# Next block's layer norm moved into the softmax units, with its transposes behind the second value bank

**Profile.** How to read it: one execution, slowest core, us unless ns; L and a number is a source line. 1 busy time by engine, 2 the same in 40 slices (tenths; PEclk the granted TensorE clock), 3 DMA queues, 4 the chain that set the end, 5 groups by cost and what they waited for, 6 DMA issues and landing times.

```text
span 453.9 us, 7222 instructions
## 1 busy us (share of the span) xinstructions
PE 412.9 (91%) x2546; PEld 356.2 (78%) x2546; DVE 364.0 (80%) x612; ACT 253.5 (56%) x433; POOL 216.4 (48%) x185
## 2 busy tenths in 40 slices
PE   7975979989998999989999899979999899999997
PEld 6863768769886888769887688868897698878977
DVE  4899598886998699985998879985899869875551
ACT  2793618852388335862388523873358633884270
POOL 3689326852098223952168520981239520781020
PEclk9998899989999999999999999998999999999999
DMA  5800010000100020000100010000200000000101
GB/s 125 254 1 1 1 46 2 0 1 30 65 0 2 1 69 23 0 0 23 46 23 0 0 63 29 0 0 0 69 23 0 0 23 5 19 1 1 46 1 46
DMA packets 13303, 11.85 MB, mean 26 GB/s; under 512 B 2739, under 2 KB 13031, under 8 KB 13287
## 3 DMA queue, kind: packets, MB, share of 16 engines
q1 hardware_dynamic: 12743, 11.60, 8.2%
q10 hardware_dynamic: 544, 0.03, 0.1%
HBM read 7.44 MB, written 4.19 MB: 26 GB/s over the span
## 4 chain that ended last, share of the span: by engine, by line
PE 44%; DVE 36%; issue 12%; ACT 5%; DMA 1%; POOL 1%; DVEq 0%; SPq 0%; ACTq 0%; POOLq 0%
PE g_ps L284 20%; PE s_ps L284 10%; DVE s_sub L671 6%; DVE smax L667 6%; PE t_ps L292 5%; DVE vy L614 4%; DVE st L600 3%; DVE qT L635 3%; PE s_ps L306 3%; PE t_ps L349 3%; DVE count L726 3%; PE t_ps L284 3%; DVE xn L622 2%; DVE x L719 2%; DVE y L612 2%
## 5 line engine op out<-in xcount | busy, mean ns | idle before, releaser
L824 POOL TENSOR_TENSOR hT<-h_f,hT 128x512 fp32r<-128x512 f32 x56 | 88.6, 1582 | 100.1 <-ACT h_f L509 98.1
L284 PE MATMUL g_ps<-x2nT,w 128*128 128x512 f32 x384 | 99.2, 395 | 0.8 <-DVE x2nT L628 0.8
L284 PEld LDWEIGHTS g_ps<-w,hT 128*128 128x128 f32 x672 | 81.4, 189 | 1.4
L284 PE MATMUL g_ps<-w,hT 128*128 128x256 f32 x672 | 82.0, 279 | 0.0
L284 PEld LDWEIGHTS g_ps<-x2nT,w 128*128 128x128 f32 x384 | 68.9, 188 | 13.9 <-ACT h_f L509 1.4
L284 PE MATMUL s_ps<-pT,v_cur 128*128 128x512 f32 x288 | 75.8, 421 | 0.0
L518 ACT ACTIVATE pT<-t_ps 128x640 fp32r<-128x640 f32 x60 | 42.3, 705 | 47.3 <-PE t_ps L349 46.2
L284 PEld LDWEIGHTS s_ps<-pT,v_cur 128*128 128x128 f32 x288 | 57.3, 203 | 11.9
L644 DVE TENSOR_TENSOR pT<-e_f,pT 128x640 fp32r<-128x640 f32 x43 | 58.2, 1355 | 7.4 <-ACT e_f L522 7.4
L667 DVE TENSOR_REDUCE smax<-s_ps 128x8 f32<-128x616 f32 x64 | 50.4, 788 | 4.5 <-PE s_ps L306 4.1
L671 DVE TENSOR_TENSOR s_sub<-s_ps,smax 128x616 f32<-128x616 f32 x64 | 50.8, 794 | 2.6
(11 more groups left out here) (89 smaller groups left out, 570.3 us busy)
## 6 DMA issues: line engine op xcount, KB each, us to landing
x_sb<-in_x_dram SPq DMA_DIRECT2D x7, 512.0 KB, 3.6
out_dram<-x2b SPq DMA_DIRECT2D x14, 256.0 KB, 2.1
w_raw<-in_L_ffn_W_dram SPq DMA_DIRECT2D x2, 1024.0 KB, 8.3
x_sb<-in_x_dram SPq DMA_DIRECT2D x2, 256.0 KB, 3.2
out_dram<-x2b SPq DMA_DIRECT2D x4, 128.0 KB, 1.7
ctx_sb<-in_ctx_dram SPq DMA_DIRECT2D x1, 308.0 KB
wq_raw<-in_L_xattn_Wq_dram SPq DMA_DIRECT2D x1, 256.0 KB, 5.7
wo_raw<-in_L_xattn_Wo_dram SPq DMA_DIRECT2D x1, 256.0 KB, 5.0
```

The lines of the kernel that those rows point to most:

```text
L284: last = nc.tensor.matmul(o, lhs(a, s), rhs(b, s), start=(j == 0), stop=(j == n - 1))
L824: nc.gpsimd.tensor_tensor(hT[:, LO, k, :], h_f[:, k % 2, :], f(hT[:, HI, k, :]), ALU.subtract).then_inc(h_lo, 1)
```

**Starting point.**

| what | value |
|---|---|
| median of 3 runs | 454.12 us (452.37 to 455.78) |
| span of the profiled execution | 453.9 us |
| PE busy | 412.9 us, 91% |
| DVE busy | 364.0 us, 80% |
| ACT busy | 253.5 us, 56% |
| POOL busy | 216.4 us, 48% |
| chain that ended last | PE 44%, DVE 36%, issue 12%, ACT 5% |

**Task.**

```python
def _layernorm(x, axis=-1, eps=1e-05):
    m = jnp.mean(x, axis=axis, keepdims=True)
    v = jnp.var(x, axis=axis, keepdims=True)
    return (x - m) / jnp.sqrt(v + eps)

# xattn(q, k, v)
    qh = (q @ Wq + bq).reshape(B, S, H, D_K).transpose(0, 2, 1, 3)
    kh = k @ Wk + bk
    vh = v @ Wv + bv
    scores = jnp.einsum('bhqd,bkd->bhqk', qh, kh) / jnp.sqrt(jnp.float32(D_K))
    p = jax.nn.softmax(scores, axis=-1)
    out = jnp.einsum('bhqk,bkd->bhqd', p, vh)
    return out.transpose(0, 2, 1, 3).reshape(B, S, H * D_K) @ Wo + bo
# ffn(h)
    return jax.nn.relu(h @ W1 + b1) @ W2 + b2

x = x + xattn(_layernorm(x, axis=-1), ctx, ctx, Wq, bq, Wk, bk, Wv, bv, Wo, bo)
x = x + ffn(_layernorm(x, axis=-1), W1, b1, W2, b2)
```

**Modification.** The statistics of the next block's rows are spread over units 1 and 2 (2 and 3 in the first step) and not 1, 2, 4 and 5 (all 7). The moments are made in unit 4, ACT takes its two small functions behind the hidden rows of unit 4, and DVE makes the normalised rows in unit 6, behind the subtraction of that unit and ahead of the maximum of unit 7. PE transposes them behind the second value bank in every step, once the last exponentials have left the bank. In each norm the negated mean and one of the four refinement instructions are gone: the mean is subtracted directly, and the correction is folded into the products (the two signs cancel: both factors are negative). POOL waits for the normalised rows ahead of the weights' low parts in the first step and ahead of the value rows in all. The dummy instruction in front of the second norm is a `memset` of one column and not a `tensor_scalar` of four.

```diff
-STAT_UNITS_0, STAT_UNITS = (7, 7, 7, 7), (1, 2, 4, 5)
+STAT_UNITS_0, STAT_UNITS = (2, 2, 3, 3), (1, 1, 2, 2)
+MOMENTS_UNIT, NORM_UNIT = 4, 6
...
         def rows_after(ffn):
-            return 2 if ffn else 1
+            return 1
...
                     if more and g == rows_after(ffn):
+                        eng.wait_ge(e_done, 8 * (i + 1))
                         transpose_rows(xn, xn_done, xnT_ps, i + 1)
...
             def inv_std(n, i):
-                eng.wait_ge(nmean_done[n], i + 1)
+                eng.wait_ge(aggr_done[n], 4 * (i + 1))
...
-                if more:
-                    inv_std(0, i + 1)
+                    if more and k == MOMENTS_UNIT:
+                        inv_std(0, i + 1)
...
                 for t in range(NT):
                     nc.vector.bn_aggr(mv[n][:, t, :], st[n][:, t, :]).then_inc(aggr_done[n], 1)
-                eng.wait_ge(aggr_done[n], 4 * (i + 1))
-                nc.vector.tensor_scalar(nmean[n][:, :], mv[n][:, :, 0], -1.0, None, ALU.mult).then_inc(nmean_done[n], 1)
 
             def normed(n, dst, src, done, i):
                 eng.wait_ge(rstd_done[n], i + 1)
-                nc.vector.tensor_tensor(y2[n][:, :], rstd[n][:, :], rstd[n][:, :], ALU.mult).then_inc(refined[n], 1)
-                eng.wait_ge(refined[n], 4 * i + 1)
+                nc.vector.scalar_tensor_tensor(y2[n][:, :], rstd[n][:, :], -0.5, rstd[n][:, :],
+                                               ALU.mult, ALU.mult).then_inc(refined[n], 1)
+                eng.wait_ge(refined[n], 3 * i + 1)
                 nc.vector.scalar_tensor_tensor(vy2[n][:, :], mv[n][:, :, 1], EPS, y2[n][:, :],
                                                ALU.add, ALU.mult).then_inc(refined[n], 1)
-                eng.wait_ge(refined[n], 4 * i + 2)
-                nc.vector.tensor_scalar(corr[n][:, :], vy2[n][:, :], -0.5, 1.5, ALU.mult, ALU.add).then_inc(refined[n], 1)
-                eng.wait_ge(refined[n], 4 * i + 3)
-                nc.vector.tensor_tensor(istd[n][:, :], rstd[n][:, :], corr[n][:, :], ALU.mult).then_inc(refined[n], 1)
-                eng.wait_ge(refined[n], 4 * i + 4)
+                eng.wait_ge(refined[n], 3 * i + 2)
+                nc.vector.scalar_tensor_tensor(istd[n][:, :], vy2[n][:, :], 1.5, rstd[n][:, :],
+                                               ALU.add, ALU.mult).then_inc(refined[n], 1)
+                eng.wait_ge(refined[n], 3 * i + 3)
                 for t in range(NT):
-                    nc.vector.tensor_scalar(dst[:, t, :], src[:, t, :], nmean[n][:, t:t + 1],
-                                            istd[n][:, t:t + 1], ALU.add, ALU.mult).then_inc(done, 1)
+                    nc.vector.tensor_scalar(dst[:, t, :], src[:, t, :], mv[n][:, t, 0:1],
+                                            istd[n][:, t:t + 1], ALU.subtract, ALU.mult).then_inc(done, 1)
...
-                    if more and k == 7:
+                    if more and k == MOMENTS_UNIT:
                         moments(0, i + 1)
+                    if more and k == NORM_UNIT:
+                        normed(0, xn, x_sb, xn_done, i + 1)
                 prob_low(i, UNITS - 2)
                 prob_low(i, UNITS - 1)
-                if more:
-                    normed(0, xn, x_sb, xn_done, i + 1)
...
-                nc.vector.tensor_scalar(count2[:, :], st[1][:, :, 0], 2.0, None, ALU.mult)
+                nc.vector.memset(held[:, :], 0.0)
...
                     keys(i + 1)
+                    eng.wait_ge(xn_done, 4 * (i + 2))
```

More of the change, by code:

```diff
@@ L123, in xattn_ffn @@
         mv = [sb(f"mv{n}", [P, NT, 2]) for n in (1, 2)]
-        nmean = [sb(f"nmean{n}", [P, NT]) for n in (1, 2)]
         lnv = [sb(f"lnv{n}", [P, NT]) for n in (1, 2)]
@@ L128, in xattn_ffn @@
         vy2 = [sb(f"vy2_{n}", [P, NT]) for n in (1, 2)]
-        corr = [sb(f"corr{n}", [P, NT]) for n in (1, 2)]
         istd = [sb(f"istd{n}", [P, NT]) for n in (1, 2)]
-        count2 = sb("count2", [P, NT])
+        held = sb("held", [P, 1])
         with ExitStack() as early:
@@ L172, in xattn_ffn @@
         aggr_done = [sem(f"aggr{n}_done") for n in (1, 2)]
-        nmean_done = [sem(f"nmean{n}_done") for n in (1, 2)]
         lnv_done = [sem(f"lnv{n}_done") for n in (1, 2)]
@@ L680, in step @@
                         maximum(i, k)
-                    if more and ffn and k == 7:
+                    if more and k == MOMENTS_UNIT:
                         eng.wait_ge(stats_done[0], 4 * (i + 2))
@@ L691, in step @@
                         stats(0, x_sb, i + 1, [t for t in range(NT) if stat_units[t] == k])
-                    if not ffn and k == 7:
-                        eng.wait_ge(stats_done[0], 4 * (i + 2))
-                    if more and k == 7:
+                    if more and k == MOMENTS_UNIT:
                         moments(0, i + 1)
+                    if more and k == NORM_UNIT:
+                        normed(0, xn, x_sb, xn_done, i + 1)
                 prob_low(i, UNITS - 2)
                 prob_low(i, UNITS - 1)
-                if more:
-                    normed(0, xn, x_sb, xn_done, i + 1)
                 for g in range(4):
```

**Outcome.** The kernel after took 464.6 us in the median of four runs (462.17 to 464.66), the kernel before 453.49 us in its four (452.37 to 455.78): a ratio of 1.02, with a 95% interval of 1.0147 to 1.0253. It is slower, by about 11 us. The spans of the two profiled executions differ by 8.7 us (453.9 and 462.6).

The account below looks back on a forecast made before the run. PE was taken to bound the kernel (412.9 of 453.9 us busy). 454 + 17 (middle steps) - 3 (second norm) - 3 (first step) = 465 us, range 450 to 476.

Parts of the forecast that it names:

- wait for xn and its transposes: PE's 1.93 us wait ahead of xn's transposes goes in six middle steps, worth about 12 us.
- the norm's DVE instructions wait for POOL's: In unit 6, seven DVE norm instructions meet three of POOL's: 4.5 us, rest 1.1; unit 7's subtraction about 4.7 us later.
- the delay reaches PE whole: Ahead of unit 7, PE already waits 0.59 us with nothing to put in between, so all 4.7 us reach it.
- the wait was priced as idle time alone: Middle steps: 4.7 - 1.93 = 2.8 us lost each, six times 17 us; no term for slower products behind the wait.
- the second norm gains only its two instructions: Second norm: two small DVE instructions of about 0.2 us go, PE awaits its end; about 3 us over the kernel.
- 3 us for the first step's xn: First step: four xn instructions took 5.13 us beside POOL's weights; 3 us credited there.
- The strongest way to the other side: Unit 6: DVE and POOL interleave unheld, norm costs DVE about 1.9 us, nearly all waits saved: about 441 us.

**Why the total came out as predicted, and three of its steps did not.**

**The main cause.** The change is slower because the norm of the next block, put ahead of the last unit's work on DVE, delays that unit by 4.2 us in each of six steps, and PE, standing still for 4.78 us, falls to 1.2 GHz (a granted clock of 0.50 in the next 4 us) for the products that follow. The shorter norms alone, without the move, brought the kernel from 454.2 to 439.5 us; the move then costs about 25 us, up to 464.6. With PE kept busy by unused small products through that wait, and the wait as long as ever, the kernel took 449.25 us, so that about 15 of those 25 us are the clock (13.5 us over the six middle steps of the traces). With POOL's work beside the norm nearly taken out in five steps it took 446.65 us.

One middle step, from the rows of the two traces, before against after (of before, a step in which the clock held):

| PE, one middle step | before | after | difference | predicted |
|---|---|---|---|---|
| wait ahead of unit 7's transposes | 0.59 | 4.78 | +4.19 | +4.7 |
| those transposes and the first 18 value products, start to start | 4.77 | 7.01 | +2.24 | 0 |
| wait for xn and its transposes | 1.93 + 1.16 | 0.79 | -2.30 | -1.93 |
| wait for xn2 and its transposes | 1.06 + 1.16 | 0.79 | -1.43 | about -0.4 |
| sum | | | +2.70 | +2.4 |

(4.77 is 0.52 us for the transposes and 18 of 27 parts of the 6.38 us that the three banks took.) Value products of the kernel before, in the timeline of PE: nine behind the wait for xn in a step in which the clock fell, then the 27 and the nine of the step in the table.

```profile
201.88 3.89 PE L284 MATMUL s_ps<-pT,v_cur 128*128 128x512 f32 x9
...
246.07 6.38 PE L284 MATMUL s_ps<-pT,v_cur 128*128 128x512 f32 x27
...
255.54 2.33 PE L284 MATMUL s_ps<-pT,v_cur 128*128 128x512 f32 x9
```

From one second-norm transpose to the next, five of the six middle steps last 54.6 to 54.7 us after; the same five last 52.1 us before where the clock held and 53.7 us where it fell after the wait for xn, so the loss is about 2.6 or 0.9 us (the first of the six, a shorter one, loses 1.7 us). The six middle steps lose 11.3 us together, the first step gains 2.3 us and the last 0.4 us, which makes 8.6 of the 8.7 us between the two profiled spans. The medians lie 11.1 us apart. In the runs of this case that list both, the time is 1.7 to 2.1 us above the span, so the profiled execution before, with a span of 453.9 us, took about 455.8 us (an estimate), the slowest of its four, while the one after took 464.65 us, near its median; that is the other 2.4 us. Why that execution before was a slow one is not shown.

Set against the shorter norms alone, the move adds 4.18 us of wait and 2.24 us of slow products to a step in which the clock held, and takes away 1.98 us at xn (1.61 + 1.16 to 0.79). These 4.4 us are the whole difference of the steps (50.2 to 54.6 us), so that nothing else in the move, such as the statistics made earlier, cost or gained much.

**Right in the main: the norm's DVE instructions wait for POOL's.** The prediction read this from rows of the kernel before, set the norm's seven instructions behind three of POOL's (4.5 us, and 1.1 us for the rest), and put the delay of unit 7 at 4.7 us: 5.6 us of norm less 0.9 us for the probabilities' low part behind it, which is no longer held. It was 4.2 us: the norm took 5.0 us, and that low part 0.81 us and not 1.65. One small instruction (0.55 us) and the four xn (4.11 us, 1.38 when free) were held by four POOL instructions, and the two other small ones met a gap of POOL's. With POOL's instructions cut to 16 columns the xn took 1.38 us and PE's wait fell from 4.78 to 2.03 us, so 2.75 us of it were the hold on the xn; the small instruction was still held there (0.54 us). The Trainium skill, in "GPSIMD Engine Reference", section 1, Specifications, gives VectorE and GpSimd a shared SBUF interface, with contention for DVE instructions that have two SBUF inputs or run in a two-port mode. The trace agrees for the small instructions with two SBUF tensors (held 0.55 us; 0.16 us free) and for the one with one tensor from PSUM (two in 1.53 us beside POOL's sum, the same as without it). The held `tensor_scalar` instructions have one SBUF tensor, and no run here shows in which mode they ran. That the wait lasts to the end of the POOL instruction is read from the rows: the 1.77 us of the dummy instruction in front of the second norm and the 2.33 us of the variance's product (`vy2`) before, and the 0.55 us of the first small instruction after, all end within 0.05 us of one.

**Right: the delay reaches PE whole.** PE already waited 0.59 us there and its program order holds nothing to put in between; of the 4.2 us on DVE, 4.19 us came out as idle time of PE.

**Wrong step: the wait was priced as idle time alone.** The prediction set no price on what PE does after standing still: it took the products behind the wait to run as fast as before. The transposes and the first 18 products behind the wait ran at a granted clock of 0.50 (1.2 GHz) for the first 4 us and took 2.24 us longer; small products in the gap kept the clock at 1.00 and took the 18 products from 6.19 to 4.35 us and the kernel from 464.6 to 449.25 us. Over six steps this term is 13.4 us, more than the net loss of the kernel. The Trainium skill, in "TensorE: Matmul & The Clock Gate", section "HAM oscillation — how this bites in real kernels", describes the same pattern, a wait in each turn of a loop behind which the next products start at half clock; the trace agrees, with a granted clock of 0.50 in the 4 us behind each of the six waits and 18 products in 6.15 to 6.28 us.

**Wrong step: the second norm gains only its two instructions.** The prediction counted only the two small DVE instructions that were taken out, about 0.4 us a step. Measured, PE's wait of 1.06 us went altogether, and the transposes, no longer fed one by one, take 0.79 us from start to start and not 1.16. The cause is the dummy instruction, a `tensor_scalar` that POOL's sum held for 1.77 us, and that the prediction passed over: it became a memset of 0.06 us that is not held. With that replacement alone the kernel took 449.52 us, because the negated mean, also a `tensor_scalar`, was then held in its place (1.35 us); with the negated mean gone as well, and the shorter refinement in both norms, it took 439.5 us.

**Wrong step: 3 us for the first step's xn.** The prediction credited them for instructions that were held by POOL's weights (5.13 us). The second norm's transposes came 2.3 us sooner there, and 1.65 us of that is the second norm's own wait (2.10 to 0.45 us). The xn were held by other POOL work instead (4.13 us), and PE's wait of 5.73 us ahead of unit 7 took the place of the one behind the units. About 0.6 us remains of the 3.

So the total was right by luck: the direction and the delay were foreseen, but the largest term was missing, and the errors cancel. Over six middle steps the missing clock term is 13.4 us too little. Against it stand 3.0 us too much for the delay of unit 7, 2.2 us too little saved on xn's transposes, 6.2 us too little saved on the second norm, and 4.7 us for the kernel before, which lost its own clock behind the wait for xn in three of the six steps (1.56 us each), a loss that the move also took away. Together that is 2.7 us less than the 14.2 us that the prediction comes to for these steps, and 11.3 us were measured. Against its 465 us stand 464.6.

**The strongest way to the other side**, DVE and POOL side by side in unit 6 without holding each other, at about 441 us, did not happen: with POOL's work there cut short the four xn took 1.38 us, beside its full work 4.11 us.

**What to carry to other kernels.**

Before work is moved from one stage of an engine to another, ask what the other engine has under way there: a DVE instruction of 0.16 us lasted 0.55 us beside a subtraction of POOL's and 2.33 us beside its sum. A wait of PE is priced with the products behind it, at the clock that the rows show there, and filling such a wait with unused products can be worth nearly as much as shortening it (449.25 us against 446.65 us here, the latter with POOL's work left out in five steps only). Where a change bundles a rewrite with a move, time the rewrite alone: here it gains 14.7 us, and the move spends about 25 us.

**What the runs showed of the hardware.**

- The clock fell behind waits of very different length: behind all waits of 4.78 us and more (granted clock 0.50 to 0.65 in the next 4 us), behind all five of 2.03 to 2.05 us in the run with light POOL work (granted clock 0.57 to 0.59 in the next 4 us), behind three of the six of 1.93 to 1.95 us in the kernel before (nine value products took 3.89 us there and 2.33 us in the others), behind one of six of 1.90 to 1.94 us with the memset alone, behind one of six of 1.61 or 1.62 us with the shorter norms alone, and in the first step of two runs behind one of 0.96 us (0.50 in the next 2 us). It held behind one of 0.95 us in the first step of the kernel after, and behind one of 2.36 us, in the first step of the run with PE kept busy (18 products in 4.36 us), so that the length of the wait alone does not say it.
- Not every DVE instruction is held by POOL. Held: the small instructions with two SBUF tensors, `tensor_scalar` of four columns with constants (1.77 and 1.35 us, 0.17 us free) and of 256 columns with per-row scalars (four in 4.11 us, 1.38 us free). Not held beside POOL's sum of 2.4 us: a memset (0.06 us), the moments (three in 0.28 us), and an instruction with one tensor in PSUM (two in 1.53 us).
- A hold passes on: once the instruction that waited for POOL's sum is gone, the next one that POOL can hold waits in its place (the negated mean, 0.17 to 1.35 us).
